# AdaLN block with linear attention and FP4 feed-forward on 8 cores: the order of VectorE in the feed-forward seam, full rows in the last chunk of the down product, and earlier transposes of h of the last two tiles

**Profile.** One profiled execution on the slowest core, in us unless ns is written; L12 is line 12 of the kernel. 1 busy time (PEld: TensorE's weight loads), 2 busy tenths in 40 slices (PEclk: granted clock), 3 DMA queues, 4 the chain that ended last, 5 costly groups with the idle time before them and its releaser, 6 DMA issues.

```text
span 200.1 us, 3431 instructions; the slowest of 8 cores (197.1 to 200.1 us)
## 1 busy us (share of the span) xinstructions
PE 176.4 (88%) x1197; PEld 133.9 (67%) x1197; DVE 141.6 (71%) x325; ACT 100.1 (50%) x197; POOL 110.1 (55%) x140
## 2 busy tenths in 40 slices
PE   3989899999977989999989699948959999999784
PEld 3976346644566854588868488837848978878673
DVE  0277788891797982576858866988896899769841
ACT  2204879779967774454575534532622432431420
POOL 5178266299359855041575693587667744354500
PEclk9975999999999999999999999996987999999999
DMA  4999950000000000000000000000000000000010
GB/s 100 253 279 326 287 187 3 2 0 2 0 3 0 0 3 0 0 3 2 0 5 3 0 0 3 0 0 0 0 5 0 26 26 0 29 28 0 26 52 29
DMA packets 6677, 8.43 MB, mean 42 GB/s; under 512 B 514, under 2 KB 5506, under 8 KB 6660
## 3 DMA queue, kind: packets, MB, share of 16 engines
q1 hardware_dynamic: 6512, 8.19, 13.7%
q10 hardware_dynamic: 148, 0.01, 0.1%
HBM read 7.16 MB, written 1.05 MB: 41 GB/s over the span
## 4 chain that ended last, share of the span: by engine, by line
PE 41%; DVE 23%; ACT 13%; issue 10%; POOL 7%; DMA 5%; SPq 0%; ACTq 0%; POOLq 0%; DVEq 0%
PE banks L1123 10%; PE banks L1081 7%; DMA wmod_sb<-wmod 5%; PE banks L1014 3%; PE banks L919 3%; ACT ex L651 2%; ACT ex L656 2%; PE banks L946 2%; PE banks L971 2%; PE banks L1097 1%; PE banks L962 1%; PE banks L888 1%; PE banks L1027 1%; DVE f_xa L1405 1%; DVE f_hsc L1447 1%
## 5 line engine op out<-in xcount | busy, mean ns | idle before, releaser
L1081 PE MATMUL banks<-guH,f_xqTH 128*128 128x512 f32 (+1 forms) x48 | 19.4, 404 | 0.0
L491 POOL TENSOR_TENSOR f_hv<-f_h,f_hr 128x704 f32<-128x704 f32 (+2 forms) x10 | 12.1, 1213 | 11.7 <-DVE f_hr L1450 11.7
L443 POOL TENSOR_SCALAR_AFFINE_SELECT sT<-sT 128x1024 f32<-128x1024 f32 x8 | 8.8, 1094 | 17.7 <-ACT sT L743 17.7
L1081 PE MATMUL banks<-guL,f_xqTH 128*128 128x512 f32 (+1 forms) x48 | 18.1, 378 | 0.0
L1081 PE MATMUL banks<-guH,f_xqTL 128*128 128x512 f32 (+1 forms) x48 | 18.1, 376 | 0.0
L888 PE MATMUL banks<-wqkv,hT 128*128 128x512 f32 x32 | 16.4, 639 | 0.9 <-ACT banks L633 0.9
L919 PE MATMUL banks<-hT,wqkv 128*128 128x512 f32 x32 | 15.1, 605 | 1.2 <-DVE phiT L1284 1.2
L721 ACT ACTIVATE hqTH<-banks 128x512 fp32r<-128x512 f32 x8 | 4.8, 596 | 22.5 <-PE banks L1097 22.5
L483 POOL TENSOR_TENSOR f_ha<-f_ha,f_hnsc 128x704 f32<-128x704 f32 (+2 forms) x10 | 11.4, 1148 | 8.3 <-DVE f_ha L1428 8.2
L1123 PE MATMUL banks<-wdH,hqTH 128*128 128x256 f32 (+1 forms) x48 | 14.4, 320 | 1.7 <-ACT hqTH L721 1.1
L1284 DVE SCALAR_TENSOR_TENSOR phiT<-banks,bqk,ex 128x512 f32<-128x512 f32 x8 | 6.0, 751 | 11.3 <-ACT ex L656 11.3
(11 more groups left out here) (170 smaller groups left out, 505.2 us busy)
## 6 DMA issues: line engine op xcount, KB each, us to landing
phiT<-x_first SPq DMA_DIRECT2D x2, 512.0 KB, 10.4
X<-x_own SPq DMA_DIRECT2D x2, 512.0 KB, 10.6
wmod_sb<-wmod SPq DMA_DIRECT2D x1, 1024.0 KB, 12.9
out<-X SPq DMA_DIRECT2D x8, 128.0 KB, 1.7
raw_d<-w_down SPq DMA_DIRECT2D x1, 704.0 KB, 10.2
raw_gu<-w_gate SPq DMA_DIRECT2D x1, 640.0 KB, 10.6
raw_gu<-w_up SPq DMA_DIRECT2D x1, 640.0 KB, 9.2
wmod_sb<-wmod SPq DMA_DIRECT2D x1, 512.0 KB, 9.5
```

The lines of the kernel that those rows point to most:

```text
L443: nc.gpsimd.affine_select(out=b, in_=b, compare_op=ALU.is_ge, fill=0.0, base=0, pattern=[[0, HPC], [1, P]], channel_multiplier=-1).then_in ...
L491: nc.gpsimd.tensor_tensor(blocks(hv[:, T % 2, lo:hi]), blocks(h[:, T % 2, lo:hi]), per_block(hr[:, T % 4, lo // BLK:hi // BLK], (hi - lo) ...
L1081: last = nc.tensor.matmul(banks[:, base + piece, 0:w], x[:, T // 2 % 2, kc, p, :], g[:, kc, lo:lo + w], start=(n == 0), stop=(n == len(pro ...
```

**Old kernel.**

- time, median of 3 runs: 200.99 us (200.56 to 201.46)
- profiled execution: its time, and the span of its slowest core: 201.81 us, 200.1 us
- spans of the 8 cores: 197.1 to 200.1 us
- TensorE busy, share of the span: 176.4 us, 88%
- VectorE busy: 141.6 us, 71%
- GpSimd busy: 110.1 us, 55%
- ScalarE busy: 100.1 us, 50%
- chain that ended last, by engine: PE 41%, DVE 23%, ACT 13%, issue 10%, POOL 7%, DMA 5%
- largest line in that chain: the down product, L1123, 10%

**Reference program.**

```python
h = layernorm(x) * (1 + ca) + sa
q, k, v = phi(h @ Wq.T + bq), phi(h @ Wk.T + bk), h @ Wv.T + bv      # phi(z) = elu(z) + 1
x = x + ga * (causal_linear_attention(q, k, v) @ Wo.T + bo)
h = layernorm(x) * (1 + cb) + sb

def fp4_quant_dequant(x):            # along the last dim, in blocks of 16
    scale = max(max(abs(block)) / 6, 1e-12)
    return GRID[searchsorted(MID, abs(block / scale))] * sign(block) * scale

def fp4_linear(x, w):
    return fp4_quant_dequant(x) @ fp4_quant_dequant(w).T

g = silu(fp4_linear(h, w_gate)) * fp4_linear(h, w_up)                # 256 -> 704
x = x + gb * fp4_linear(g, w_down)                                   # 704 -> 256
```

**Patch.**

- The down product's last chunk uses all 128 rows; the upper 64 rows of the two weight tensors are set to zero once at the start (h's transposes are padded with zeros already).
- In the seam, VectorE's order is another: maxima and scales of x before the shift of the norm, each piece of h through its scales before the next, and `normalised` of the last attention tile and `x_low` before the second piece of `h_round`. TensorE transposes x of feed-forward tiles 2 and 3 before the last piece of gate-up 1. ScalarE and VectorE also exchange two steps in the attention loop, and ScalarE makes the high part of one weight job at another place.
- After the last gate-up, TensorE transposes h of tile 6 directly behind that of tile 5, into banks 1 and 2, and h of tile 7 between the two parts of down 6, whose sum lies in bank 5. VectorE has an order of its own for these tiles.

```diff
@@ -239,8 +239,11 @@
         state_sum = banks[:, 5, 0:HEADS * VE].rearrange("p (c h e) -> p c h e", c=DC, e=VE)
         GU_BANK = (0, 5)
         gu_ps = [banks[:, b:b + 3].rearrange("p b n -> p (b n)") for b in GU_BANK]
-        hTa_ps, y_ps = banks[:, 3, 0:FA * P], banks[:, 4, 0:D]
-        HTB_AT = {T: (4, D) for T in range(OWN - 3)} | {OWN - 3: (0, 0), OWN - 2: (5, 0), OWN - 1: (0, 0)}
+        HTA_BANK = {T: 1 if T == OWN - 2 else 3 for T in range(OWN)}
+        HTB_AT = {T: (4, D) for T in range(OWN - 3)} | {OWN - 3: (0, 0), OWN - 2: (2, 0), OWN - 1: (0, 0)}
+        Y_BANK = {T: 5 if T == OWN - 2 else 4 for T in range(OWN)}
+        hTa_ps = [banks[:, HTA_BANK[T], 0:FA * P] for T in range(OWN)]
+        y_ps = [banks[:, Y_BANK[T], 0:D] for T in range(OWN)]
         hTb_ps = [banks[:, b, lo:lo + (FC - FA) * P] for b, lo in (HTB_AT[T] for T in range(OWN))]
         qa_ps = banks[:, 4, :]
         ha_ps = [gu_ps[p][:, 512:512 + FF] for p in range(2)]
@@ -254,7 +257,7 @@
         names = """consts zeroed silu_ready bqk_ready onecol_ready mod_full mod_ready kvb_ready
             kvbH_ready kvb_step kvb_parts_ready kvb_full kvb_rows_ready bias_in gain_full gain_copied gain_step gain_ready rows_full rows_ready gabo_step gabo_ready
             wo_ready absmax_ready scale_ready nsc_ready rcp_ready v_ready a_ready s_ready q_ready wq_ready
-            weights_full weightsH_ready guL_ready wdL_ready""".split()
+            weights_full weightsH_ready guL_ready wdL_ready wd_padded""".split()
         W = {n: sem("w_" + n) for n in names}
         names = """bn_ready stats_ready ve_ready rstd_ready nmr_ready xn_ready xT_ready hT_ready
             kvproj_ready vpast_ready kpast_ready qk_ready negative_ready exp_ready phi_ready q_one_ready
@@ -718,7 +721,7 @@
                 p = T % 2
                 act.wait_ge(F["hTa"], T + 1)
                 after(act, F["y"], T - 1)
-                nc.scalar.activation(hqTH[:, p, 0:FA, :].rearrange("p c n -> p (c n)"), hTa_ps, ACT.Copy).then_inc(F["hqTHa"], 1)
+                nc.scalar.activation(hqTH[:, p, 0:FA, :].rearrange("p c n -> p (c n)"), hTa_ps[T], ACT.Copy).then_inc(F["hqTHa"], 1)
                 act.wait_ge(F["hTb"], T + 1)
                 nc.scalar.activation(hqTH[:, p, FA:FC, :].rearrange("p c n -> p (c n)"), hTb_ps[T], ACT.Copy).then_inc(F["hqTHb"], 1)
 
@@ -746,10 +749,10 @@
                     exponential(g, 0)
                 if is_own(s - 2) and s < TILES:
                     merged_transposed(s - 2)
+                if is_own(s - 1) and s < TILES:
+                    numerators_copied(s - 1)
                 if s in X_TRANSPOSE_IN and s < TILES:
                     x_high(X_TRANSPOSE_IN[s])
-                if is_own(s - 1) and s < TILES:
-                    numerators_copied(s - 1)
                 if "xT0" in jobs:
                     modulate(g, 0)
                     modulate(g, 1)
@@ -770,10 +773,14 @@
                     x_abs(X_ABS_IN[s])
                 if T == 0:
                     numerators_copied(s - 1)
-                if 0 <= T - 3 < OWN:
+                if 0 <= T - 3 < OWN - 2:
                     h_high(T - 3)
+                if T == OWN + 1:
+                    h_high(OWN - 1)
                 if 0 <= T - 1 < OWN:
                     h_abs(T - 1)
+                if T == OWN:
+                    h_high(OWN - 2)
                 if s in X_ABS_IN and s > FFN_SLOT:
                     x_abs(X_ABS_IN[s])
                 if T == 1:
@@ -793,8 +800,9 @@
             modulate(0, 0)
             exponential_ahead()
             for s in range(-1, LAST_SLOT):
-                for job in WEIGHT_JOBS_IN.get(s - 1, []):
-                    weights_high(job)
+                if s < TILES - 1:
+                    for job in WEIGHT_JOBS_IN.get(s - 1, []):
+                        weights_high(job)
                 if s == 4:
                     gain_columns()
                 if s in (5, 6):
@@ -803,6 +811,9 @@
                     attention(s)
                 for k in ABS_IN.get(s, []):
                     fp4_abs(k)
+                if s == TILES - 2:
+                    for job in WEIGHT_JOBS_IN[s]:
+                        weights_high(job)
                 if s >= FFN_SLOT - FFN_LEAD:
                     if s == FFN_SLOT - FFN_LEAD:
                         act.wait_ge(S["kvproj_ready"], PAST)
@@ -1045,10 +1056,10 @@
                     front(g, job)
                 if is_own(s - 2):
                     merged_by_channel(s - 2)
+                if is_own(s - 1):
+                    numerators(s - 1)
                 if s in X_TRANSPOSE_IN:
                     x_transposes(X_TRANSPOSE_IN[s])
-                if is_own(s - 1):
-                    numerators(s - 1)
                 for job in jobs[1] + jobs[2]:
                     front(g, job)
                 if 1 <= s < TILES:
@@ -1092,12 +1103,16 @@
                     for bank in (3, 4):
                         take(bank, None)
                 pe.wait_ge(F["hq"], made(T, 0))
-                after(pe, F["hqTLa"], T)
+                if HTA_BANK[T] == 3:
+                    after(pe, F["hqTLa"], min(T, OWN - 2))
                 for f in range(FA):
-                    last = nc.tensor.transpose(hTa_ps[:, f * P:(f + 1) * P], ha[:, p, f * P:(f + 1) * P], ident[:])
+                    last = nc.tensor.transpose(hTa_ps[T][:, f * P:(f + 1) * P], ha[:, p, f * P:(f + 1) * P], ident[:])
                 last.then_inc(F["hTa"], 1)
                 pe.wait_ge(F["hq"], made(T))
-                after(pe, F["hqTLb"], T)
+                if T < OWN - 2:
+                    after(pe, F["hqTLb"], T)
+                if T == OWN - 1:
+                    pe.wait_ge(F["hqTLb"], OWN - 2)
                 if HTB_AT[T][0] == 4:
                     after(pe, F["out"], T)
                 else:
@@ -1106,21 +1121,26 @@
                     last = nc.tensor.transpose(hTb_ps[T][:, (f - FA) * P:(f - FA + 1) * P], ha[:, p, f * P:(f + 1) * P], ident[:])
                 last.then_inc(F["hTb"], 1)
 
-            def down(T):
+            def down(T, between=None):
                 p = T % 2
                 if T == 0:
                     pe.wait_ge(W["wdL_ready"], WD_JOBS)
-                after(pe, F["out"], T)
+                    pe.wait_ge(W["wd_padded"], 2)
+                if Y_BANK[T] == 4:
+                    after(pe, F["out"], min(T, OWN - 2))
+                else:
+                    pe.wait_ge(F["sg"], OWN)
                 if HTB_AT[T][0] == 4:
                     pe.wait_ge(F["hqTLb"], T + 1)
                 n = 0
                 for chunks, high, low in ((range(FA), "hqTHa", "hqTLa"), (range(FA, FC), "hqTHb", "hqTLb")):
+                    if n and between is not None:
+                        between()
                     for parts, ready in ((((hqTH, wdH), (hqTH, wdL)), high), (((hqTL, wdH),), low)):
                         pe.wait_ge(F[ready], T + 1)
                         for f in chunks:
-                            rows = P if f < FC - 1 else FL
                             for a, w in parts:
-                                last = nc.tensor.matmul(y_ps, a[0:rows, p, f, :], w[0:rows, f, :],
+                                last = nc.tensor.matmul(y_ps[T], a[:, p, f, :], w[:, f, :],
                                                         start=(n == 0), stop=(n == 3 * FC - 1))
                                 n += 1
                 last.then_inc(F["y"], 1)
@@ -1133,11 +1153,18 @@
                     output_product(TILES - 2)
                     gate_up(1, (0, 1))
                     numerators_by_token(TILES - 1)
+                    x_transposes(1)
                     gate_up(1, (2,))
                 elif T == 1:
                     merged_by_channel(TILES - 1)
-                    x_transposes(1)
                     output_product(TILES - 1)
+                elif T == OWN:
+                    hidden_transposes(OWN - 2)
+                    down(OWN - 3)
+                elif T == OWN + 1:
+                    down(OWN - 2, lambda: hidden_transposes(OWN - 1))
+                elif T == OWN + 2:
+                    down(OWN - 1)
                 else:
                     if T < OWN:
                         gate_up(T, (0, 1, 2))
@@ -1182,6 +1209,8 @@
                 nc.vector.tensor_scalar(mod_f[:, 2:4], b[:, 2:4], 1.0, None, ALU.add).then_inc(W["mod_ready"], 1)
 
             def biases():
+                for w in (wdH, wdL):
+                    nc.vector.memset(w[FL:P, FC - 1, :].bitcast(F32), 0.0).then_inc(W["wd_padded"], 1)
                 dve.wait_ge(in_small, 16)
                 nc.vector.tensor_scalar(bqk1[:], bqk, 1.0, None, ALU.add)
                 nc.vector.tensor_scalar(bqkn[:], bqk, -1.0, None, ALU.mult).then_inc(W["bqk_ready"], 1)
@@ -1318,8 +1347,6 @@
                     phi(g, 2)
                 if "v1" in jobs:
                     values(g, 1)
-                if s in X_TRANSPOSE_IN:
-                    x_low(X_TRANSPOSE_IN[s])
```

(37 more changed lines are left out.)

**Forecast.** The prediction took TensorE to bound the feed-forward, with VectorE close behind. Full rows ahead of the last gate-up 1.7, seam 1.0 and tail 4.0 sum to 6.7 us less: 194.3 us, between 192.3 and 197.3.

**Effect.** The kernel now needs 4.1% less time.

The changed kernel takes 192.82 us (median of 4 runs, 192.49 to 193.02) against 201.11 us before (the median of four runs; the table ahead has the first three): a ratio of 0.9589, 95% interval 0.9562 to 0.9615, or 8.3 us less. The profiled execution took 192.49 us, its slowest core (core 4) 190.8 us. Lines of the kernel have moved: in the changed kernel the down product is L1143, gate-up L1092, the transposes of x L1038.

The account below looks back on a forecast made before the run.

Parts of the forecast that it names:

- the seam: Start of the feed-forward: TensorE gets tile 15's merged rows and x's transposes 1 to 2 us earlier; 1.0 us counted.
- the tail: From the last gate-up's end to the last add's end: 16.4 us becomes 12.1 to 12.4, 4.0 less, full rows included.
- full rows: Down product's last chunk: each tile loses about 0.68 us to 64 rows; four downs before the last gate-up could give 2.7.
- discount: Four downs before the last gate-up: 1.7 of 2.7 us kept; TensorE would need 14.2 us, VectorE is busy 14.1.
- its way to end not faster: Feed-forward: VectorE paces every stage, TensorE's saved time becomes waits, clock falls to 0.77; about 200.5 us; same 0.04, slower 0.02.

**Why the prediction was right, and where its steps were not.**

The forecast was 194.3 us, between 192.3 and 197.3; the kernel took 192.82 us. Direction and range held. One step was left out, two came out smaller than forecast, and the sum came close because these misses cancel in part. By the medians the attention loop gave 2.4 us, where none was forecast; the seam up to the transposes of x of tiles 4 and 5 gave 0.5 us for 1.0, the feed-forward from there to the end of the last gate-up 0.6 us for 1.7, and the tail 4.2 us for 4.0. That the misses have opposite signs is luck.

**The main cause.** No one place makes the 8.3 us; full rows in the last chunk of the down product are the largest part. Put back to 64 rows, the changed kernel took 198.23 us, 5.4 us more (3.8 us by the medians of the stretches, more on the slowest core); with the old order of the last attention slot put back it took 3.1 us more, with the old order of the tail 2.0 us, with VectorE's old order in the seam 0.1 us. These add up to 10.6 us, more than 8.3, since 64 rows and the longer wait in the attention slot also leave TensorE at a lower clock for longer (on the slowest core with 64 rows at 0.50 over 6.94 us, instead of 0.51 over 5.75 us). Full rows alone in the kernel before took 198.59 us, 2.7 us less by the medians; in the profiled execution the median span of the cores fell by 3.9 us, but two cores ran at 0.81 of the clock at the end, and the slowest had lost its time ahead of the feed-forward.

**Full rows: size right, discount right only in the old order.** The prediction took 0.68 us for each down product. The last six products went from 1.39 to 0.72 us, 0.67 us less. It then kept only 1.7 of 2.7 us for the four downs ahead of the last gate-up, because VectorE was busy almost as long as TensorE; how much that takes was not worked out. With full rows alone in the kernel before, where the clock was mostly at 1.00 there, these four downs gave 0.47, 0.11 and, two together, 1.07 us by the medians, 1.65 us in all. The rest went into TensorE's waits for VectorE's adds, which come late in VectorE's order: behind down 1 this wait grew from 0.82 to 1.44 us. In the changed kernel, too, the stretch with downs 2 and 3 became 1.08 us shorter (15.73 to 14.65 us), and of 2 x 0.67 = 1.34 us the missing 0.3 us went into the same waits (0.26 and 0.17 us in the timeline of core 4).

What the 64 rows cost shows in TensorE's weight loads, of the same six products of tile 4 and of the transposes behind them, before and after:

```profile
183.00 0.19 PEld L1123 LDWEIGHTS banks<-wdL,hqTH 128*128 128x128 f32 x1
183.32 0.18 PEld L1123 LDWEIGHTS banks<-wdH,hqTH 64*128 64x128 f32 x1
183.43 0.19 PEld L1123 LDWEIGHTS banks<-wdL,hqTH 64*128 64x128 f32 x1
183.75 0.50 PEld L1123 LDWEIGHTS banks<-wdH,hqTL 128*128 128x128 f32 x2
184.38 0.42 PEld L1097 LDWEIGHTS banks<-ident,f_ha 128*128 128x128 f32 x4
```

```profile
177.89 0.19 PEld L1143 LDWEIGHTS banks<-wdL,hqTH 128*128 128x128 f32 x1
178.01 0.19 PEld L1143 LDWEIGHTS banks<-wdH,hqTH 128*128 128x128 f32 x1
178.13 0.19 PEld L1143 LDWEIGHTS banks<-wdL,hqTH 128*128 128x128 f32 x1
178.25 0.31 PEld L1143 LDWEIGHTS banks<-wdH,hqTL 128*128 128x128 f32 x2
```

Where the number of rows changes, a load starts 0.32 us after the one ahead of it (183.00 to 183.32, 183.43 to 183.75), and where it stays, 0.11 to 0.12 us, also from one 64-row load to the next (183.32 to 183.43). So it is the change that costs, about 0.2 us, and a down product with its transposes behind it has four of them: full to 64 and back, and the same again. The Trainium skill, page "TensorEngine Tiling (Array Packing)", section "Tiling Modes", says that a change of tiling mode drains TensorE, and lists 64 x 128 beside 128 x 128 as a mode. The trace agrees as far as it goes: the delay stands at each change and not between two 64-row products; a drain as such is not a row of it. An order of the products with fewer changes was not run.

**In the changed kernel the clock took more than the discount.** From the transposes of x of tiles 4 and 5 to the end of the last gate-up the gain was 32.10 - 31.53 = 0.6 us, not 1.7. The prediction named a fall of the clock behind longer waits only as its way to end not faster. TensorE now waits 4.14 us for the next rounded x, instead of 1.74 us on five cores and 2.35 to 2.47 us on three, and down 0 behind it runs at the lower clock (0.51 on the slowest core): 5.69 us to gate-up 4 by the median for 4.12 us before. With the wait filled by 30 products whose result is overwritten the clock stayed at 1.00, that stretch took 3.73 us, and it and the next took 15.9 us together instead of 16.9. The Trainium skill, page "TensorE: Matmul & The Clock Gate", section "What's actually happening", gives two states of the clock, half rate when idle and full rate when busy; the 0.51 behind the wait and the 1.00 behind the filled one agree with it.

**The seam: 1.0 us forecast, about nothing in the end.** That VectorE's own work sets when the next x is ready was right: it was busy 13.25 of the 14.41 us ahead of it, and TensorE, which started gate-up 2 sooner by 2.8 us, 8.92. From gate-up 0 to that x the stretch became 29.54 - 29.00 = 0.5 us shorter, and the longer wait gave it back through the clock. With VectorE's old order in the seam, all else kept, the kernel took 192.94 us, no difference from 192.82 that these runs resolve.

**The step left out: the attention loop.** The prediction counted nothing there. Before, TensorE stood 2.08 us in the last attention slot, waiting for the rounded x of the first two feed-forward tiles, with the numerators behind them in program order though they were ready. The diff swaps the two, and the wait fell to 0.58 us. The stretch ahead of gate-up 0 went from 60.47 to 58.08 us by the medians. On the cores where the clock did not fall in it, it went from 59.0 to 57.55 us, 1.5 us, as much as the wait. On three of the eight cores before, the clock fell behind this wait (the eight products of the numerators took 1.92 us there, 1.06 us after), and the way from its end to gate-up 0 took 5.8 instead of 4.25 us; after, on none. Undoing the swap alone cost 3.1 us. The forecast's seam began at 118 us, and this wait ends at 115.5 us: the list of changes names only ScalarE and VectorE for the attention loop, TensorE's swap stood in the diff, and no row of the trace was set beside it.

**The tail: right in size, by another path.** 4.0 us were forecast from the end of the last gate-up, 4.2 us came (15.75 to 11.57 us). The forecast let the scaling of the last h set the end, 8.5 us after the last gate-up. That scaling ended 184.78 - 176.46 = 8.3 us after it, but TensorE came to the transposes of this h without a wait (184.43 and 184.87), so its own work set the end, and that the two agree so closely is luck. The gain has two parts: 2.0 us of rows (13.58 us with 64 rows) and 2.2 us of order (13.75 us with the old one). With the old order and full rows TensorE waited 2.43 us there, in the changed kernel 0.66 us, as the transposes of the next h run while ScalarE copies and VectorE adds.

**What to carry to other kernels.**

A reduction cut into full chunks and a shorter last one can be cheaper with the last chunk padded with zeros to full rows: here 0.67 us for each down product of 18 matmuls, as each change between 128 and 64 rows cost about 0.2 us. An engine's wait is filled best by work that is already ready and only stands behind the wait in program order, so every swap in a diff is worth one look at the wait that it moves across. A gain on one engine that ends in the same wait elsewhere may cost the clock: on five of eight cores the wait grew from 1.74 to 4.14 us, and the median of the stretch right behind it by 1.6 us.

**What the runs showed of the hardware.**

**VectorE's small scale steps end when GpSimd's operation ends.** The timeline after in the seam, VectorE and GpSimd:

```profile
132.02 1.29 POOL L460 TENSOR_TENSOR f_h<-f_h,sb_row 128x512 f32<-128x512 f32 x1
132.05 1.30 DVE L1476 TENSOR_SCALAR f_hsc<-f_hmax 128x44 f32<-128x44 f32 x1
```

and in the tail:

```profile
179.06 1.06 POOL L494 TENSOR_TENSOR f_hv<-f_h,f_hr 128x512 f32<-128x512 f32 x1 [0.59 <-DVE f_hr L1479]
...
179.22 0.92 DVE L1476 TENSOR_SCALAR f_hsc<-f_hmax 128x12 f32<-128x12 f32 x1
```

The step of 44 columns lasts 1.30 us and ends at 133.35, GpSimd's at 133.31; that of 12 columns lasts 0.92 us and ends at 180.14, GpSimd's at 180.12. With GpSimd idle the 44 columns took 0.18 us (at 140.82 in the same trace). VectorE's new order in the seam still meets GpSimd three times so (0.70, 0.54 and 1.30 us). The Trainium skill, page "GPSIMD Engine Reference", section "Specifications", says that GpSimd shares its SBUF interfaces with VectorE, with contention for VectorE's instructions in a 2-port mode or with two SBUF inputs. The ends that agree within 0.04 us fit that; whether these steps run in such a mode is in no row.

**A clock between the two levels.** In the run with full rows alone, cores 6 and 7 had 0.82 of the clock over 16.17 us in which TensorE was busy 16.01 us (on core 6; the 12.15 us ahead of it, 10.73 of them busy, had 1.00), while core 5 had 1.00 over the same work (14.66 us). In the run with the filled wait it was cores 4 and 5 (0.82 over 16.13 us, TensorE busy 15.97 us, on core 4). A window that lies wholly inside, core 6 and core 5 with full rows alone:

```profile
165.00:190.00 25.00, 23.48 (x143) 21.41 (x142) 18.37 (x37) 7.45 (x14) 9.94 (x12) 0.81 0.07 22
```

```profile
165.00:190.00 25.00, 22.15 (x153) 20.08 (x152) 19.28 (x39) 8.55 (x16) 9.94 (x12) 1.00 0.08 27
```

This is neither 1.2 nor 2.4 GHz. The Trainium skill, page "TensorE: Matmul & The Clock Gate", section "Seeing it yourself", names 13/16 (0.8125) as a peak-current limit for a whole die. The level agrees; here two of a die's four cores showed it and core 5 did not, so the measurement says less than a whole die. What brought it on was not tried.
